# Decay differences at partitions 0 and 64, with the chunks alternating between them

**Trace summary.** The page is one execution under the profiler, slowest core; times in us unless marked ns, Lnnn a source line. Parts: engine busy times, 40 slices in busy tenths (PEclk is TensorE's granted clock), DMA queues, the critical chain, the costliest instruction groups (busy, mean ns, idle before and its releaser), DMA issues. The chain is left out here.

```text
span 1701.1 us, 28755 instructions
## 1 busy us (share of the span) xinstructions
PE 1654.2 (97%) x10908; PEld 1399.3 (82%) x10908; DVE 1277.8 (75%) x2068; ACT 1026.6 (60%) x1424; POOL 843.2 (50%) x572
## 2 busy tenths in 40 slices
PE   5889999999999999999999999999998899999999
PEld 4678888888888888888888888888887688888887
DVE  5888767676767677676767777676767898888896
ACT  3454467666666767666666767666666454544442
POOL 3612267676767677676767667676766100000000
PEclk9899999999999999999999999999999899999999
DMA  3031133333333323233333323333234643333321
GB/s 133 1 115 41 38 105 121 95 115 102 105 116 101 120 95 120 95 116 105 103 118 102 120 95 116 99 111 110 101 120 149 239 170 129 121 124 147 149 99 50
DMA packets 92280, 187.63 MB, mean 110 GB/s; under 512 B 7280, under 2 KB 43248, under 8 KB 89968
## 3 DMA queue, kind: packets, MB, share of 16 engines
q1 hardware_dynamic: 92144, 185.79, 32.4%
HBM read 146.70 MB, written 39.06 MB: 109 GB/s over the span
## 5 line engine op out<-in xcount | busy, mean ns | idle before, releaser
L58 PE MATMUL bank<-x_hi,w_hi 128*128 128x512 f32 x1152 | 460.4, 400 | 3.0 <-DVE bc L535 1.4
L60 PE MATMUL bank<-x_hi,w_lo 128*128 128x512 f32 x1152 | 451.3, 392 | 0.0
L59 PE MATMUL bank<-x_lo,w_hi 128*128 128x512 f32 x1152 | 450.4, 391 | 0.0
L949 DVE TENSOR_TENSOR em<-em,cb 128x1024 f32<-128x1024 f32 x128 | 232.1, 1814 | 103.6 <-ACT em L878 103.6
L535 DVE SCALAR_TENSOR_TENSOR hs<-bank,par_tile,hs 128x511 f32<-128x511 f32 (+2 forms) x384 | 286.7, 747 | 20.1 <-ACT hs L527 2.4
L1012 POOL TENSOR_TENSOR xw<-xd,to_end 128x384 f32<-128x384 f32 x128 | 104.2, 835 | 348.0 <-DVE xd L940 348.0
L58 PEld LDWEIGHTS bank<-x_hi,w_hi 128*128 128x128 f32 x1152 | 216.7, 188 | 47.7 <-issue 3.5
L60 PEld LDWEIGHTS bank<-x_hi,w_lo 128*128 128x128 f32 x1152 | 216.1, 188 | 46.0
L59 PEld LDWEIGHTS bank<-x_lo,w_hi 128*128 128x128 f32 x1152 | 216.7, 188 | 42.4
L972 DVE SCALAR_TENSOR_TENSOR yg<-hs,par_tile,bank 128x512 f32<-128x512 f32 x128 | 95.7, 747 | 198.3 <-PE bank L845 198.3
L1021 POOL TENSOR_TENSOR cg<-grow,c_ch 128x768 f32<-128x768 f32 x128 | 234.3, 1851 | 0.0
(11 more groups left out here) (170 smaller groups left out, 2950.8 us busy)
## 6 DMA issues: line engine op xcount, KB each, us to landing
grow<-cs_grow SPq DMA_DIRECT2D x128, 384.0 KB, 4.0
w_raw<-w_pairs SPq DMA_DIRECT2D x72, 512.0 KB, 4.3
gated<-yg SPq DMA_DIRECT2D x128, 256.0 KB, 2.0
g_raw<-gated SPq DMA_DIRECT2D x15, 2048.0 KB, 8.2
cb<-w_out SPq DMA_DIRECT2D x16, 1024.0 KB, 7.2
xt<-x SPq DMA_DIRECT2D x4, 512.0 KB, 5.3
x_plus_ffn<-cb SPq DMA_DIRECT2D x8, 256.0 KB, 2.1
acc<-x_plus_ffn SPq DMA_DIRECT2D x1, 2048.0 KB, 10.7
```

The costliest lines, as they stand in the source:

```text
L58: pe.matmul(out, a_hi, b_hi, start=first, stop=False)
L59: pe.matmul(out, a_hi, b_lo, start=False, stop=False)
L60: return pe.matmul(out, a_lo, b_hi, start=False, stop=last)
L949: dve.tensor_tensor(em[:, b].rearrange("p h c l -> p h (c l)"), em[:, b].rearrange("p h c l -> p h (c l)"), cb[:, b, q:q + 1].rearrange("p ...
```

**Starting point.**

| | us |
|---|---|
| median of 3 runs | 1704.06 |
| the profiled execution, its own time | 1702.81 |
| its span | 1701.1 |
| TensorE (PE) busy | 1654.2 (97%) |
| weight loads (PEld) busy | 1399.3 (82%) |
| VectorE busy | 1277.8 (75%) |
| ScalarE busy | 1026.6 (60%) |
| GpSimd busy | 843.2 (50%) |
| the four-matmul decay product, L820, all 512 records | 76.8 |

**Task.**

```python
A_cs = jnp.cumsum(A_dt, axis=-1)
Lmat = jnp.exp(segsum(A_dt))            # exp(A_cs[l] - A_cs[s]) for l >= s
Gm = jnp.einsum('bclhn,bcshn->bclsh', Cc, Bc)
M = Gm * Lmat.transpose(0, 2, 3, 4, 1)
Y_diag = jnp.einsum('bclsh,bcshp->bclhp', M, X)
```

**Modification.** The nine rows of both operands also lie at partitions 64 to 72 (two more DMAs per tile, and the constant rows set there too). The operands are passed as nine partitions instead of 128: chunks 0 and 1 read the rows at partition 0, chunks 2 and 3 those at 64, and the matmuls are issued in the order 0, 2, 1, 3. The semaphore counts follow.

```diff
+            LANES = (0, 64)
...
-                    pool.memset(seg_s[0:9], 1.0)
-                    pool.memset(seg_l[0:6, :, 1], -1.0)
-                    pool.memset(seg_l[0:3, :, 0], -1.0).then_inc(consts, 1)
-                    pool.wait_ge(consts, 3)
-                    pool.memset(seg_l[0:3, :, 1], 0.0).then_inc(consts, 1)
+                    for at in LANES:
+                        pool.memset(seg_s[at:at + 9], 1.0)
+                        pool.memset(seg_l[at:at + 6, :, 1], -1.0)
+                        pool.memset(seg_l[at:at + 3, :, 0], -1.0).then_inc(consts, 1)
+                    pool.wait_ge(consts, 4)
+                    for at in LANES:
+                        pool.memset(seg_l[at:at + 3, :, 1], 0.0).then_inc(consts, 1)
...
-                sp.dma_start(seg_s[0:6, slot], rows.rearrange("h j n -> (h j) n")).then_inc(seg_loaded[slot], 16)
-                sp.dma_start(seg_l[6:9, slot], rows.rearrange("h j n -> j h n")).then_inc(seg_loaded[slot], 16)
+                for at in LANES:
+                    sp.dma_start(seg_s[at:at + 6, slot], rows.rearrange("h j n -> (h j) n")).then_inc(seg_loaded[slot], 16)
+                    sp.dma_start(seg_l[at + 6:at + 9, slot], rows.rearrange("h j n -> j h n")).then_inc(seg_loaded[slot], 16)
...
-                            pe.wait_ge(seg_loaded[q], (t // 2 + 1) * 32)
+                            pe.wait_ge(seg_loaded[q], (t // 2 + 1) * 64)
                         after(pe, "exp_done", u - 1)
-                        for c in range(NC):
-                            last = pe.matmul(seg_bank[:, c], seg_s[:, q, bass.ts(NC * b + c, CH)],
-                                             seg_l[:, q, :, bass.ts(NC * b + c, CH)], start=True, stop=True)
+                        for c in (0, 2, 1, 3):
+                            at9 = bass.ds(LANES[c // 2], 9)
+                            last = pe.matmul(seg_bank[:, c], seg_s[at9, q, bass.ts(NC * b + c, CH)],
+                                             seg_l[at9, q, :, bass.ts(NC * b + c, CH)], start=True, stop=True)
                         last.then_inc(s["seg_full"], 1)
```

More of the change, by code:

```diff
@@ L573, in _ @@
                     rounds(sp, lambda g, k: load_pair(sp, g + 2))
-                    sp.wait_ge(consts, 5)
+                    sp.wait_ge(consts, 7)
                     sp.wait_ge(pieces_stored, 16)
```

**After the run.** Run time went up by 0.59%.

The changed kernel takes 1713.62 us (median of 4 runs, 1711.86 to 1714.02), beside 1703.39 us for the kernel before: 1.0059 times as long, 95% interval 1.0041 to 1.0076. It is 10.2 us slower, and the range and the direction of the prediction held.

A forecast was written before the change was run, and what follows sets the result against it. The prediction took TensorE to bound the stage: 1704 us, less 28 from pairing, plus 33 for entering and leaving the divided array, plus about 1 for pairs not starting together, gave 1710 us, range 1692 to 1728.

The forecast's parts named there:

- TensorE sets the pace of the stage: Stage of the decay product: TensorE is busy for all 17.2 us of a tile, so savings or costs reach the end 128 times.
- Row parts of the array pair as column parts do: Inside the decay product: four matmuls take 0.22 us instead of 0.44, 28 us gained over 128 products.
- Each change of the division costs 0.13 us: Entering and leaving the decay product among whole-array matmuls: 0.10 to 0.17 us a change, say 0.13; 33 us lost.
- The sum: Whole kernel: pairing gain against edge loss leaves 5 us more, plus about 1 for pairs that don't start together; 1710 us.
- The two extra loads per tile cost nothing: Loads of the second copy of the rows: issued a tile ahead, they cost nothing.
- The way to faster: Edges of the decay product: row parts cost only half as much, 17 us, giving 1693 us; chance of faster 0.23.

**Why the prediction was right.**

The main cause of the outcome: the matmuls of the decay product, cut to nine rows so that two can run side by side, divide TensorE's array otherwise than the matmuls around them, and entering and leaving that division costs more than the pairs save. With the nine-row operands alone, in one place and without pairs, the kernel took 1738.17 us, 35.3 us or 0.28 us per product more than the kernel before; the second copy of the rows, which makes the pairs, brought 25 us or 0.20 us per product back; 10.2 us remain.

Point by point:

- TensorE sets the pace of the stage, so what it loses there reaches the end. Right: a tile's period rose from 17.43 to 17.60 us with TensorE busy throughout, and 64 x 0.17 = 10.9 us is close to the span's difference of 10.6.
- Row parts of the array pair as column parts do, which turns 0.44 us into 0.22, 28 us over 128 products, less about 1 us for pairs that don't start together. Right in mechanism, a little too large: the record of four matmuls shrank from 0.60 to 0.39 us, 0.21 less or 27 us in all, and 25 us came back in time. The Trainium skill, page "TensorEngine Tiling (Array Packing)", section "Theoretical Speedup", gives a speedup of up to 2x for a tiling by two, where a dimension is at most 64. The trace agrees for the inside of the product: four starts in 0.12 us and a last stream of 0.11, against 0.44.
- Each change of the division costs 0.13 us, 0.26 for entering and leaving, 33 us in all. This term was a little too small: by the trace entering costs 0.10 and leaving 0.20, and by the time of the unpaired kernel both together 0.28 us, 35 us in all. The estimate was taken from column halves, where 0.10 to 0.17 was read at each edge. At both edges a weight load waits without a semaphore being named: ahead of the product 64 times for 0.17 us, where no such wait was listed before, and behind it 112 times instead of 8. The same page of the Trainium skill, section "Key Properties", says that a change of the tiling mode, as against a change of the tile within a mode, drains TensorE. The trace agrees: 0.21 us pass between the product's last load and the next one where there was 0.01, while its own four loads, which move between the two places, take 0.11 us together and leave no such gap.
- The sum, 6 us more and 1710 us, came out 4 us short of the measured 10 more, from both terms: 2 us less from pairing and 2 us more at the edges. As it is the difference of two terms of some 30 us each, an error of 0.05 us per product would have turned its sign. That the direction held owes something to luck; the mechanism does not.
- The two extra loads per tile cost nothing. Right: with the loads and the order of the matmuls alone changed, the kernel took 1702.22 us beside 1702.84.
- The way to faster, edges at half the price and 1693 us, did not come about, as the edges were dearer than read, not cheaper.

A check on the cause: with the first of a tile's two products put behind the output matmuls, which already divide the array by columns, one change of division per tile is spared. The changed kernel then took 1700.16 us, 13 us less, while the same move in the kernel before took 3.6 us off. The difference is 9 us, or 0.14 us for each change spared.

**What to carry to other kernels.**

Cutting a matmul's operands to the few rows that hold data is not free: it changed how the array is divided, and each visit to such a division between whole-array matmuls cost 0.28 us here, so it pays only when the pairs save more than that per visit. Four matmuls of 256 columns saved 0.20 to 0.21, which is too few. Two ways out follow from this: to gather more of them behind one entry, which was not tried, or to put them where the division changes anyway. With one of a tile's two products put there, the pairs won 0.06 us at that place, and the kernel as a whole was no faster than one with whole-array matmuls in the same order (1700.16 against 1699.20 us). Padding with rows of zeros cost no time in a matmul that streams the same columns: 0.11 us each with 128 rows and with nine.

**What the hardware showed that was not expected.**

Leaving the division cost twice what entering did: 0.20 us to the second whole-array matmul behind it against 0.10 ahead of it, in the paired and in the unpaired kernel alike. And the order of whole-array work behind the column-divided outputs mattered by itself: with the bf16 product first and the transposes second instead of the other way round, the stretch from the last outputs to the second projection matmul took 1.87 us instead of 1.92 and the kernel 3.6 us less (0.9978, 0.9968 to 0.9987). Why is open.
